# Two graph layers on one core: 24 of 98 destination blocks summed from gathered edge rows

### What is the reference?

```python
def _L0_gnn_ref(x, W0, b0, W1, b1, W2, b2, edge_src, edge_dst):
    for i in range(2):
        h_self = x @ W1[i] + b1[i]
        h_nb = x @ W0[i] + b0[i]
        agg = segment_sum(h_nb[edge_src], edge_dst, num_segments=n)
        x = concatenate([h_self, agg], -1) @ W2[i] + b2[i]
        x = x / std(x, axis=-1, ddof=1, keepdims=True)
    return x

def _L1_gnn_ref(x, edge_index, edge_attr, ...):
    edge_input = concatenate([x[src], edge_attr], -1)
    messages = gelu(edge_input @ mW1 + mb1) @ mW2 + mb2
    gates = sigmoid(gelu(edge_input @ gW1 + gb1) @ gW2 + gb2)
    aggregated = segment_sum(messages * gates, dst, num_segments=n)
    update = gelu(concatenate([x, aggregated], -1) @ uW1 + ub1) @ uW2 + ub2
    h = x + update
    return layernorm(h) * ln_g + ln_b

h = maximum(layernorm(x), 0); x = x + _L0_gnn_ref(h, ..., src, dst)
h = maximum(layernorm(x), 0); x = x + _L1_gnn_ref(h, ...)
```

### What does the change do?

Destination blocks 0 to 23 are no longer built as counts in either layer; blocks 24 to 97 are. For a block of the first kind GpSimd loads two runs of edge lists (source and destination) and issues 34 indirect transfers, each of which gathers the 288-column bf16 term rows of 128 edges from DRAM. VectorE compares the destinations with 0 to 127, and TensorE multiplies each one-hot tile with its gathered rows, 34 products into a PSUM tile of their own. One such block is spread over three steps of the other kind, as 8, 8 and 1 pairs in the first layer and 9, 8 and 0 in the second. The ring of gathered tiles holds 17. The terms are stored to DRAM for the gathers (`g_rows`), and the edge lists are copied with a pad. The first layer keeps two hot buffers instead of four. In the second layer the row loads and stores of a block move from GpSimd's queue to ScalarE's. A second chain normalizes the gathered blocks.

```diff
+NZ = 24
+ND = NBLK - NZ
+ZT = 34
+ZP = ZT // 2
+ZE = ZT * P
+ZRUN, ZRUN2 = (8, 8, 1), (9, 8, 0)
+NBODY = NZ // 2
+G0 = NZ // 2
+NG = ND // 2
+GR = NG + 1
+HR = ND + 1
+ZROUNDS = (E - 1) // ZE + 1
...
-HOTS = 4
+HOTS = 2
...
+        src_pad = nc.dram_tensor("src_pad", (E + PADS, 1), I32, kind="Internal").ap()
+        dst_pad = nc.dram_tensor("dst_pad", (E + PADS, 1), I32, kind="Internal").ap()
+        g_rows = nc.dram_tensor("g_rows", (N, Q3), BF16, kind="Internal").ap()
...
+                    def terms_out(b):
+                        sp.wait_ge(low_done, b + 1)
+                        for rows, first, last in pieces(b):
+                            at = (5 * b + first) * P
+                            sp.dma_start(g_rows[at:at + (last - first - 1) * P + rows, :]
+                                         .rearrange("(i p) q -> p i q", p=rows),
+                                         g3[0:rows, 5 * b + first:5 * b + last, :]).then_inc(rows_out, 16)
+                        return 16 * len(pieces(b))
                     for b in range(batches):
...
+        def pair_hots(dve, to, of_rel):
+            shape = [P, P, SIDE]
+            return dve.tensor_tensor(to, codes_of[:, 0:P, :], of_rel.unsqueeze(1).broadcast_to(shape), ALU.is_equal)
+
+        def pair_sums(pe, p_z, hot, got, j):
+            for k in range(SIDE):
+                t = SIDE * j + k
+                last = pe.matmul(p_z[:, 0:Q3], hot[:, :, k], got[:, t % ZP, :], start=t == 0, stop=t == ZT - 1)
+            return last
+
+        def edge_runs(pool, to_src, to_dst, z, rec_in):
+            at = bass.IndirectOffsetOnAxis(z_idx[:, z:z + 1], axis=0)
+            pool.indirect_dma_start(to_src, None, src_pad, at).then_inc(rec_in, 16)
+            pool.indirect_dma_start(to_dst, None, dst_pad, at).then_inc(rec_in, 16)
+
+        def edge_rows(pool, to, of_src, t, sem):
+            return pool.indirect_dma_start(to, None, g_rows, bass.IndirectOffsetOnAxis(of_src[:, t:t + 1], axis=0))\
+                .then_inc(sem, 16)
...
-                        step(r, 0, 0, True, False, False, True)
-                        step(r, 0, 1, True, True, False, True)
-                        with eng.Fori(1, NPAIR - 1) as i:
-                            step(r, i, 0, True, True, True, True)
-                            step(r, i, 1, True, True, True, True)
-                        step(r, NPAIR - 1, 0, True, True, True, True)
-                        step(r, NPAIR - 1, 1, True, True, True, False)
-                        step(r, NPAIR, 0, False, True, True, False)
-                        step(r, NPAIR, 1, False, False, True, False)
+                        step(r, 0, 0, True, False, False, True, None)
+                        step(r, 0, 1, True, True, False, True, None)
+                        with eng.Fori(0, NBODY) as b:
+                            for k in range(6):
+                                step(r, b * 3 + (1 + k // 2), k % 2, True, True, True, True, (b, k // 3, k % 3))
+                        step(r, NG, 0, False, True, True, False, None)
+                        step(r, NG, 1, False, False, True, False, None)
+
+                def runs(z):
+
+                    (b, h, part), first = z, sum(ZRUN[0:z[2]])
+                    return [(j, (ZP * h + j) % 2) for j in range(first, first + ZRUN[part])]
 
                 @block.gpsimd
                 def _(pool):
...
+                        group(0)
+                        block_runs(0)
+                        group(1)
+                        for z in range(NZ):
+                            pool.wait_ge(z_rec, r * (32 * NZ) + (32 * z + 32))
+                            hold(pool)
+                            for t in range(ZT):
+                                pool.wait_ge(z_done, r * (ZP * NZ) + (ZP * z + (t + ZP) // 2 + 1))
+                                hold(pool)
+                                edge_rows(pool, z_got[:, t % ZP, :], z_src[:, z % 2, :], t, z_tile[t % ZP])
+                                if z % 2 == 0 and t == 8:
+                                    group(2 + 3 * (z // 2))
+                                if t == 20 and z + 1 < NZ:
+                                    block_runs(z + 1)
+                                if t == 29:
+                                    group(3 + 3 * (z // 2) + z % 2)
+
                 @block.sync
...
+                    def z_relative(r, z, h):
+                        at = r * NZ + z
+                        dve.wait_ge(z_rec, at * 32 + 32)
+                        hold(dve)
+                        dve.tensor_tensor(z_rel[:, :], z_dst[:, h, :],
+                                          neg_block[:, bass.ds(z, 1)].broadcast_to([P, ZT]), ALU.add)\
+                            .then_inc(z_rel_done, 1)
+                        dve.wait_ge(z_rel_done, at + 3)
+                        hold(dve)
+
+                    def z_pair(at, j, slot):
+                        dve.wait_ge(z_done, at * ZP + (j + 16))
+                        hold(dve)
+                        pair_hots(dve, z_hot[:, slot, :, :], z_rel[:, SIDE * j:SIDE * (j + 1)]).then_inc(z_hots, 1)
+
...
+                    def z_total(at):
+                        dve.wait_ge(z_done, at * ZP + 2 * ZP)
+                        dve.wait_ge(z_ready, at * 16 + 16)
+                        dve.wait_ge(z_out, at * 16 + 16)
+                        hold(dve)
+                        dve.tensor_reduce(z_sum[:, :], three_parts(p_z), AX.X, ALU.add).then_inc(z_used, 1)
+                        dve.wait_ge(z_used, at + 2)
+                        hold(dve)
+                        dve.tensor_tensor(z_sum[:, :], z_sum[:, :], z_in[:, :], ALU.add).then_inc(z_summed, 1)
+                        dve.wait_ge(z_summed, at + 2)
+                        hold(dve)
+                        dve.bn_stats(z_stat[:, :], z_sum[:, :]).then_inc(z_stat_done, 1)
+                        dve.wait_ge(z_stat_done, at + 1)
+                        hold(dve)
+                        dve.bn_aggr(z_mv[:, :], z_stat[:, :]).then_inc(z_var, 1)
...
+                            if z and t < ZRUN[z[2]]:
+                                z_pair(at, *runs(z)[t])
+                            if z and z[2] == 2 and t == 4:
+                                z_total(at)
+                            if z and z[2] == 2 and t == 6:
+                                z_scaled(at)
...
+                    def z_pair(at, j, slot):
+                        pe.wait_ge(z_hots, at * ZP + (j + 1))
+                        for t in (SIDE * j, SIDE * j + 1):
+                            pe.wait_ge(z_tile[t % ZP], at * 32 + (16 * (t // ZP) + 16))
+                        if j == 0:
+                            pe.wait_ge(z_used, at + 1)
+                        hold(pe)
+                        pair_sums(pe, p_z, z_hot[:, slot, :, :], z_got, j).then_inc(z_done, 1)
...
+                            if z and q % 2 == 1 and q // 2 < ZRUN[z[2]]:
+                                z_pair(at, *runs(z)[q // 2])
...
-                p_build = own.enter_context(nc.psum_tensor(tag + "build", [P, 2, QUAD, PC], F32))
+                p_build = own.enter_context(nc.psum_tensor(tag + "build", [P, QUAD, PC], F32))
+                p_z = own.enter_context(nc.psum_tensor(tag + "z", [DB, 512], F32))
+                p_zs = own.enter_context(nc.psum_tensor(tag + "zs", [DB, 512], F32))
+                pz_turn, pz_pre = p_zs[0:D, 0:P], p_zs[:, P:P + 2 * D]
...
-                        step(r, 0, 0, True, False)
-                        with eng.Fori(0, NPAIR - 1) as i:
-                            step(r, i, 1, True, True)
-                            step(r, i + 1, 0, True, True)
-                        step(r, NPAIR - 1, 1, True, True)
-                        step(r, NPAIR, 0, False, True)
+                        step(r, 0, 0, True, False, None)
+                        with eng.Fori(0, NBODY) as b:
+                            for k in range(6):
+                                step(r, b * 3 + (k + 1) // 2, (k + 1) % 2, True, True, (b, k // 3, k % 3))
+                        step(r, NG - 1, 1, True, True, None)
+                        step(r, NG, 0, False, True, None)
                         if rebuild:
...
-                    pool.sem_inc(y_free, 2)
-                    pool.sem_inc(mid_free, 1)
-                    pool.sem_inc(pre_free, 1)
-
-                    def step(r, i, u, dense, chain):
-                        d, n = 2 * i + u, r * NBLK + 2 * i + u
-                        if dense:
-                            pool.wait_ge(sum_done, n + 1)
+                    rounds = rounds_dense(pool)
+                    with pool.Fori(0, rounds) as r:
+                        pool.wait_ge(moved, r + 1)
+                        hold(pool)
+
+                        def block_runs(z):
...
+                            for t in range(ZT):
+                                pool.wait_ge(z_done, r * (ZP * NZ) + (ZP * z + (t + ZP) // 2 + 1))
+                                hold(pool)
```

(52 more changed lines are left out.)

485 lines of the change are left out of this document (380 added, 105 removed).

### What did one profiled run look like?

How to read it: one execution, slowest core, us unless ns; L and a number is a source line. 1 busy time by engine, 2 the same in 40 slices (tenths; PEclk the granted TensorE clock), 3 DMA queues, 4 the chain that set the end, 5 groups by cost and what they waited for, 6 DMA issues and landing times.

```text
span 7507.4 us, 143989 instructions
## 1 busy us (share of the span) xinstructions
PE 6840.1 (91%) x41778; PEld 5953.5 (79%) x41779; DVE 3894.5 (52%) x13878; ACT 2821.7 (38%) x5244; POOL 3344.4 (45%) x3732
## 2 busy tenths in 40 slices
PE   1199999999999999998899999999999999999998
PEld 1188888888887887886788888888888888888887
DVE  7557777777751111111555555555555555555554
ACT  3057777777761111111233333333333333333333
POOL 1100000000001222221777777777777777777776
PEclk8579999999988999999555555555555555555555
DMA  4234444444436777776333333333333333333332
GB/s 129 84 129 181 196 182 197 180 198 180 197 154 228 282 282 275 281 281 227 94 94 94 94 94 94 94 94 94 94 94 94 94 94 94 94 94 94 94 94 79
DMA packets 376825, 1094.01 MB, mean 146 GB/s; under 512 B 187276, under 2 KB 242051, under 8 KB 325673
## 3 DMA queue, kind: packets, MB, share of 16 engines
q1 hardware_dynamic: 199902, 729.57, 26.9%
q0 software_dynamic: 174096, 362.89, 17.5%
q10 hardware_dynamic: 2744, 0.67, 0.1%
HBM read 731.21 MB, written 361.59 MB: 146 GB/s over the span
## 4 chain that ended last, share of the span: by engine, by line
POOL 39%; issue 12%; POOLq 0%; DMA 0%; PE 0%; DVE 0%; DVEq 0%; ACT 0%; SPq 0%; ACTq 0%
POOL g_got L1450 39%; POOLq L1446 0%; POOLq L157 0%; DMA g_idx<-idx_dram 0%; PE g_seg L1553 0%; DMA g_got<-rows_p,g_idx 0%; DMA g_x_row<-x_mid 0%; DMA out<-g_row 0%; DVEq L1459 0%; ACT L1577 0%; POOLq L1422 0%; DVE g_sums L1462 0%; SPq L406 0%; DVE g_row L1636 0%; PE g_node L1525 0%
## 5 line engine op out<-in xcount | busy, mean ns | idle before, releaser
L1450 POOL DMA_INDIRECT g_got<-rows_p,g_idx x3125 | 2958.5, 947 | 974.0 <-issue 974.0
L1543 PE MATMUL g_edge<-w_edge,g_attr 32*128 32x192 f32 (+2 forms) x7500 | 2360.1, 500 | 30.8 <-DMA g_attr<-in_edge_t 30.8
L1543 PEld LDWEIGHTS g_edge<-w_edge,g_attr 32*128 32x128 f32 x7500 | 2044.9, 327 | 98.2 <-issue 74.6
L1553 PEld LDWEIGHTS g_seg<-g_hot,g_msg 128*97 128x97 f32 x6250 | 1067.1, 280 | 571.5 <-DVE g_sums L1462 345.7
L1643 DVE TENSOR_TENSOR g_got<-g_got,g_edge 128x960 f32<-128x960 f32 x625 | 721.3, 1154 | 1428.9 <-DMA g_got<-rows_p,g_idx 1422.5
L809 ACT ACTIVATE blk<-a_build 128x784 bf16<-128x784 f32 x1568 | 1281.6, 824 | 427.6 <-PE a_build L804 417.2
L1037 PE MATMUL a_y<-g,blk 128*128 128x288 bf16 x9604 | 1411.5, 285 | 0.3 <-ACT blk L809 0.3
L1588 ACT ACTIVATE g_got<-g_got 128x480 f32<-128x480 f32 x625 | 376.6, 603 | 2723.8 <-DVE g_got L1643 2723.8
L1553 PE MATMUL g_seg<-g_hot,g_msg 128*97 128x32 f32 x6250 | 1143.0, 350 | 265.1 <-DVE g_sums L1462 259.5
L1350 PE MATMUL b_y<-g,blk 128*128 128x288 bf16 x9604 | 1207.3, 287 | 13.0 <-DMA blk<-blocks_a 13.0
L1350 PEld LDWEIGHTS b_y<-g,blk 128*128 128x128 bf16 x9604 | 940.9, 98 | 250.7 <-issue 13.2
(11 more groups left out here) (212 smaller groups left out, 4030.2 us busy)
## 6 DMA issues: line engine op xcount, KB each, us to landing
blocks_a<-blk SPq DMA_DIRECT2D x196, 1568.0 KB
blk<-blocks_a SPq DMA_DIRECT2D x196, 1568.0 KB, 6.7
g_got<-rows_p,g_idx POOLq DMA_INDIRECT x3125
g_attr<-in_edge_t SPq DMA_DIRECT2D x625, 80.0 KB, 2.2
rows_p<-b_pre_row POOLq DMA_DIRECT2D x97, 96.0 KB
y_rows<-t_own SPq DMA_DIRECT2D x38, 240.0 KB, 2.4
n_xin<-in_x SPq DMA_DIRECT2D x25, 187.5 KB
g_x_row<-x_mid SPq DMA_DIRECT2D x125, 37.5 KB
```

Source lines behind the costliest of these rows:

```text
L1450: pool.indirect_dma_start(got[:, k, t * pitch:t * pitch + width], None, table, bass.IndirectOffsetOnAxis(idx[:, at:at + 1], axis=0))\
L1543: i = pe.matmul(p_edge[:, RING3[k], a:b], edge[:, k, t * P:(t + 1) * P], w_edge[:, a - first:b - first], start=True, stop=True)
L1553: i = pe.matmul(p_seg[:, 0:WIN], msg[:, k, t, :], hot[:, k, t, :], start=t == 0, stop=t == TPC - 1)
```

### What were the times without the change?

| what | value |
|---|---|
| median of 3 runs | 7512.45 us |
| the profiled execution, its own time | 7508.92 us |
| its span in the profile | 7507.4 us |
| mean granted TensorE clock | 0.707 |
| PE, DVE, ACT, POOL busy share | 91%, 52%, 38%, 45% |
| DMA | 1094.01 MB, mean 146 GB/s |
| chain that ended last | POOL 39%, issue 12%, the rest below 1% each in the page |

### Faster or slower?

The edit saved 4.0% of the run time.

The kernel after takes 7211.41 us, the median of 4 runs (7204.94 to 7221.46), against 7513.39 us before on the same chip. The ratio is 0.9599, with a 95% interval of 0.9582 to 0.9615: 4.0% faster. The profiled execution has a span of 7219.5 us. The mean granted clock went from 0.707 to 0.689: the two layers, where it is near 1.00, got shorter, and the gated pass, where it is 0.50, did not.

What follows compares the result with a forecast made beforehand. TensorE was taken to bound layer one and GpSimd's gathers the gathered blocks of layer two: 7512 - 290 (layer one) - 70 (layer two) + 30 (stores and lists) = 7182 us; predicted 7185 us, range 7080 to 7390.

Steps and rivals of the forecast that it cites:

- -290 (layer one): Layer one: -318 us with TensorE still the limit, less VectorE's 1.2 us lost a block, so -290 us.
- -70 (layer two): Layer two: 24 x 47 + 40 for the ends = 1168 us against 1239, so -70 us.
- +30 (stores and lists): Whole kernel: storing the terms and the padded lists costs about 30 us.
- TensorE is the limit and a product costs at most 0.127 us: Both layers: TensorE busy 96 to 98%; 12.5 us for 98 products of 288 columns, at most 0.127 us each.
- In layer one GpSimd hides: Layer one: a gathered block takes GpSimd 49 us against 58 of TensorE, so its gathers are hidden.
- VectorE, with a fuller queue and two hot buffers, costs 1.2 us a block in layer one: Layer one: 17 added comparisons of about 0.3 us, a chain every three steps and two hot buffers lose 1.2 us a block.
- In layer two GpSimd bounds the block, at 47 us: Layer two: 34 gathers and 2 edge-run loads at 1.30 us take GpSimd 47 us against 42 of TensorE.
- The strongest way to slower: Layer two: TensorE's waits for gathers lower its clock; layer doubles to about 2000 us, total near 8000; slower overall 0.12.

### Why the forecast total was near and two of its terms were not

**The main cause.** TensorE bounded both layers before (busy 1743 of 1744 us and 1223 of 1226 us), and the change takes 24 of 98 dense steps off it, paying with products that are far fewer. In layer one 24 x 17.8 = 427 us went, and the 74 steps that are left take 1317 us at the old pace. The layer takes 1473 us. Of the rest, 107 us are the 816 added products and small ones, and 50 us are the price of the turns of a loop that had grown to six steps: 36 us in which TensorE stood still and 14 us of products at the lower clock after these stalls. With layer one's loop written out it took 1424 us. GpSimd's 816 gathers there are hidden: with all gathers left out the layer was only 10 us shorter. Layer one gives 270 of the 288 us that the profiled executions differ by (302 us by the medians).

**The forecast.** It said 7182 us from -290 (layer one), -70 (layer two) and +30 (stores and lists), and 7185 as the likeliest; 7211 was measured. Direction, range and main mechanism held; the terms were -270, -31 and +13. That the total is off by only 29 us is in part luck: the two layers together gave 59 us less than forecast, 17 us too much for stores and lists took some of that back, and the medians differ by 14 us more than the profiled executions.

- *TensorE is the limit and a product costs at most 0.127 us.* Right. In layer one without its loop (1423.7 - 1316.6 - 24 x 0.27) / 816 = 0.123 us a product, with 0.27 us for the one small product of each gathered block.
- *In layer one GpSimd hides.* Right: TensorE never waited for a gather there, although GpSimd took 1189 ns for one and not 947.
- *VectorE, with a fuller queue and two hot buffers, costs 1.2 us a block in layer one, 29 us.* Both the cause and the size missed. With the loop written out the layer took 1424 us, within 2 us of what the forecast had with TensorE alone as the limit (1744 - 318 = 1426), so VectorE's added work cost nothing that shows, and two buffers alone in the kernel before cost nothing either (ratio 0.9995). What cost was not in the forecast, and it was 50 us and not 29. The loop body grew from two steps to six so that three steps per gathered block and two buffer halves would both come out even, and every turn stopped TensorE for 3.0 to 3.7 us, 36 us in eleven turns, with the granted clock at 0.50 for a short stretch at the end of eight of them. Six steps in a body in the kernel before, with nothing else changed, cost 31 us (28.4 us in 14 stalls of TensorE); taking the loop away in the kernel after gave back 49. The longer stalls of the kernel after, 3.3 us in place of 2.0, have gathered work and two hot buffers beside the six steps, and VectorE stood still at the turn too; these were not taken apart.
  The Trainium skill, Runtime: NRT & Kernel Launch, section "Instruction fetch mechanics", says that instructions are fetched ahead in sequence only, in blocks of 256, with room for 2048 of them on TensorE, and that a taken branch whose target is not in the current window of two pages stalls until the target is fetched. This case's runs agree with the stall and with the room of 2048, and not with two pages of 256. With two steps a body the trace records some 750 instructions of TensorE (products, weight loads, waits), and there were no stalls and 24 instruction packets. With six steps it records some 2250, and there were 176 packets and a stall of 2 us at each turn. In the kernel after, the body of layer one has some 2500 and stalls, and that of layer two, some 1500, shows no stall at its turns that is put down to "issue". The figure of 2048 itself was not tested.
- *In layer two GpSimd bounds the block, at 47 us.* This term missed: -31 us and not -70. Some 13 of the 39 us are a slip in the sum: it takes the layer before as 1239 us, and by its first and last product it took 1226.4, so its own 1168 us made -58. The other 27 us are the layer itself, 1195 us in place of 1168. The price of a gather was a little high, 1.30 us, where 0.94 + 0.30 = 1.25 us were measured, so 36 issues would be 45 us. But a block took 48.7 us. The forecast took GpSimd's issues as running without a stop, and did not ask where the pairs lie. They lie 9, 8 and 0 over three steps, with a ring of 17 tiles. In the step without pairs the ring fills, and GpSimd stops for 1.4 to 6.4 us, 3.9 on average, until the first pair frees a tile. The other 17 gathers of the block and two list loads, 19 x 1.25 = 24 us, must then be issued within the two busy steps, and TensorE waits for the later ones of them to land (95.4 us in all). With the pairs spread as 7, 7 and 3 layer two took 1114.6 us, 81 less, and the kernel 7137.69 us. With gathers of a third of the bytes it took 1183.1 us, so the bytes are a small part of it; with no gathers 1069.0 us, which is what is left to TensorE.
- *Stores and lists cost 30 us.* 13 were measured: 7.5 ahead of layer one, 2.3 between the layers and 3.6 behind them. The stores of the terms went beside TensorE's work, which takes the same time between the layers (101.5 and 103.8 us).
- *The strongest way to slower, a fall of TensorE's clock in layer two to half.* As a loss of the whole layer it didn't come: TensorE was idle a tenth of layer two, in waits of 1 to 3 us, and the mean granted clock was 0.98, against 1.00 before. But the mechanism was there in small. Short stretches at 0.50 (1.2 GHz) made up 53 us of layer two, against 9 before, and 33 us of layer one, against 1. At half the pace that is some 22 and 16 us, an estimate. The forecast counted the waits alone and no price on top of them.

What stays open: why VectorE came late at the turns of layer two and no longer did when layer one's loop was written out (layer two, its code unchanged, was 19 us shorter), and why the same eleven stalls of layer one were followed by the lower clock eight times in the kernel after and twice without gathers.

### What carries over to other kernels?

When work of another kind is woven into the steps of a loop, look at the period: a ring that is drained in two steps of three must hold the surplus of the third, and if it doesn't, both sides wait in turn although neither is full on average. A body that is made longer only so that two rhythms fit can cost the bounding engine time at every turn, here 2.0 to 3.7 us; look for idle time of the bounding engine once per body, with "issue" or a releaser that was long done. Count short waits of TensorE with what follows them: here 36 us of stalls in layer one came with 14 us of slower products. An issue on an idle engine is nearly free while another engine bounds the stage, and the same issue bounds the stage once the other's steps get shorter: cost it stage by stage.

### What did the runs show of the hardware?

- One gather of 128 rows took GpSimd 944 ns in layer two and 1189 ns on average (938 to 2527) in layer one, with the same rows, sizes and table form. In layer one VectorE was busy 78% of the time, in layer two 27%. With a third of the bytes it stayed so, 945 and 1156 ns, so most of the extra time is not that of the transfer. The trace of the kernel after shows which instructions of VectorE go with it. The 191 gathers that started while VectorE was idle took 944 ns on average, and the 394 that started during the large one-hot comparison `a_m_hot` (1568 elements a partition) took 1361 ns. The 50 that started during the reduction of a finished block (`a_y_sum`) took 943 ns. Two rows of the timelines:

```profile
721.14 0.98 DVE L868 TENSOR_TENSOR a_m_hot<-codes_of,a_codes 128x1568 bf16<-128x1568 bf16 x1
721.19 1.75 POOL L916 DMA_INDIRECT a_z_got<-g_rows,a_z_src  x1 [0.30 <-issue]
```

Here the gather of 1.75 us ran through that comparison and the one behind it, and ended 0.2 us after both. The Trainium skill, SBUF — State Buffer, section "Who interferes with whom", says that VectorE and GpSimd share one pair of ports, an exclusive lock, and that a VectorE instruction with two SBUF inputs contends with a GpSimd instruction that reads SBUF. The trace agrees with that in direction; that it is the ports no run here shows. The section also says that in its own measurement `tensor_tensor`, the operation of these comparisons, did not stall transfers; here gathers beside it took 1361 ns in place of 944, and for this kernel the measurement decides.
- A gather costs GpSimd the same time for 192 and for 576 bytes a row.
- A turn of a loop body was free for TensorE with two steps in the body (47 bodies, below 5 us idle in all) and cost 2.0 us with six; with the gathered work in it and two hot buffers, 3.3 us. A body of six steps in layer two, with some 1500 recorded instructions of TensorE in place of 2250 or more, showed no stall put down to "issue"; TensorE waited there for VectorE's tiles, 1.3 to 1.7 us at most turns.
- At the end of TensorE's stalls of 3.0 to 3.7 us the granted clock was 0.50 for a short stretch eight times in eleven (twice in eleven without gathers); after stalls of 1.8 to 2.3 us it stayed at 1.00, fourteen times in fourteen.
